# First attention of a two-layer decoder kernel: rows transposed and queries copied earlier in its first two turns, row scatters issued ahead of square roots in its last turns

## The chip, the core and the metric

The kernel runs on one core of a Trainium2 chip. A core has five engines that work side by side, each through its own instructions in the order in which they are written: TensorE (PE in the profile, with its weight loads as PEld), VectorE (DVE), ScalarE (ACT), GpSimd (POOL) and SyncE (SP), which here only issues DMAs. They wait for each other through semaphores. The metric is the device time of one launch in microseconds (us), and smaller is better.

## What is computed

The reference has four parts: cross-attention with 16 heads and folded weights, a mixture of 64 experts of which each token takes 8, a second attention with 32 small heads, and a quantised feed-forward layer. The change touches the first attention and the sending of its rows to the experts.

```
x = x + _L0_xattn_ref(_layernorm(x), ctx_512, Wq, w_kc_q, w_kc_kv, W_qr, W_kr, Wo)
x = x + _L0_ffn_ref(_layernorm(x), gate_w, wg, wu, wd)      # 64 experts, top 8, 64 rows each
x = x + _L1_xattn_ref(_layernorm(x), ctx_512, ctx_512)
x = x + _L1_ffn_ref(_layernorm(x), w_gate, w_up, w_down)

# inside the first attention, for each of 16 batches of 128 rows:
scores = einsum('bhsr,bhlr->bhsl', q_r, k_r)
attn = softmax(scores)
ctx_c = einsum('bhsl,bld->bhsd', attn, kv_rope)
```

## The kernel before, in words

**Tiling.** There are 16 blocks (B = 16) of 128 rows of 256 numbers. All of X stays on the core. Ahead of the first attention the weights are multiplied together once, into N (rows to queries, all 16 heads) and V (contexts to the output).

**The turns of the first attention.** Each engine has a function `attend(b, ...)`, called for b from -3 or -2 up to 17 or 18. A turn works on several blocks at once. In turn b the queries and scores of block b+1 are made, the softmax of block b is finished, block b-1 gets its contexts and projection, block b-2 is routed to its experts, and on POOL the rows of block b-3 are sent. The helper `turn_has` says which of these exist. The turns from 4 to 11 (on ACT from 6) stand in a hardware loop, and the others are written out.

**One block's path.** DVE takes the variance (`stats`, L924 to L927), POOL the reciprocal root (`root`, L1619), DVE normalises the rows (`normed`, L931), PE transposes them into bank 7 (`turn_rows`, L495), and ACT copies that to xnT (`rows_turned`, L1383). PE then makes the queries into banks 4 and 5 (`queries`, L505), ACT copies them to qT, which is a part of MID (`queries`, L1390), and PE makes the scores in two halves q of 8 heads (`scores`, L517; banks 0 and 1 for the one half, 2 and 3 for the other). DVE takes the maxima (`maxima`, L952), ACT the 16 exponentials, 8 for each half (`exps`, L1396), DVE multiplies by the reciprocal sums (`normalise`, L944 and L945). PE transposes these into banks 4 and 5 (`turn_probs`, L533), which DVE copies for one bank (`probs_turned`, L936) and ACT for the other (L1403). Then come the contexts (L544), ACT's copy of them (L1407), and the projection (`project`, L556), which DVE adds to X (`add_attention`, L940).

**The routing.** The added block gets variance and root again (`rstd2`, POOL L1645), DVE writes the normalised row (`route_normed`, L961), PE transposes it and makes the logits of the gate (L565, L574), DVE picks 8 experts and works out the places (`choose`, `weigh`, `places`, L966 to L1016). POOL then sends each row to its 8 places in DRAM with 8 indirect DMAs (`scatter`, L1635). It issues four of them after the root of the turn and four at the turn's end. A scatter of block b waits for `row_ready` and `idx_ready` of that block.

**What follows.** After the last turns, DVE and ACT fill KZ, the key parts of the second attention (L1116, L1118, L1480), PE transposes them (L640), DVE and ACT copy them (L1122, L1484), and SP stores them (`turned`, L354). Among these stores SP issues the weights of the experts (L325, L326). Only then does SP issue the first reads of the experts' rows (`rows_in`, L361), behind a wait for all scatters. Also of use: `cleared` (SP L330) blanks `sent`, the target of the scatters, and POOL waits for that ahead of turn 2.

**What sets the order.** Nothing but the written order of the functions and the semaphores: each engine takes its next instruction when what it waits for is there.

Of the kernel before, what the change touches and what calls it, by code (L numbers as in the profile page):

```python
# [14 lines left out]
B, S, D, DC = 16, 128, 256, 64  # L15
# [56 lines left out]
def build(nc, x, ctx, fold, gate_t, wgu, wd, w1, w2, consts, out):  # L72
    es = ExitStack()
    with es:
# [339 lines left out]
        def _(pe):  # L414
# [173 lines left out]
            def attend(b, r):  # L588

                u = r % 2  # L590
                ask, back, rows, route = turn_has(b, 1, -1, 2, -2)
                if ask:
                    queries(b + 1, 1 - u)
                if back:
                    turn_probs(b - 1, 1 - u, 0, ask)
                if route:
                    route_rows(b - 2, (r + 2) % 4)
                if ask:
                    scores(b + 1, 1 - u, 0)
                if back:  # L600
                    turn_probs(b - 1, 1 - u, 1, ask)
                if route:
                    route_logits(b - 2)
                if back:
                    contexts(b - 1, 1 - u)
                if ask:
                    scores(b + 1, 1 - u, 1)
                if route:
                    route_places(b - 2, u)
                if back:  # L610
                    project(b - 1, 0)
                if rows:
                    turn_rows(b + 2, u)
                if back:
                    project(b - 1, 1)
# [273 lines left out]
        def _(dve):  # L889
# [129 lines left out]
            def attend(b, r):  # L1019

                u, s = r % 2, (r + 2) % 4
                added, cur, first, rows, back, ask = turn_has(b, -2, 0, 3, 2, -1, 1)
                if added:
                    add_attention(b - 2)
                    dve.wait_ge(x1_ready, b - 1)
                    hold(dve)
                    stats(b - 2, 2, var2_ready)
                if cur:
                    normalise(b, u, 0)
# [10 lines left out]
                if back:  # L1040
                    probs_turned(b - 1, 1)
                if rows:
                    normed(b + 2, u)
# [290 lines left out]
        def _(act):  # L1334
# [82 lines left out]
            def attend(b, u):  # L1417

                ask, back, rows, routed = turn_has(b, 1, -1, 2, -2)
                if ask:  # L1420
                    queries(b + 1, 1 - u)
                if back:
                    probs_turned(b - 1, 0)
# [12 lines left out]
                if routed:  # L1436
                    route_exp(b - 2, u)
                if ask:
                    exps(b + 1, 1 - u, 1, 0)
                if rows:  # L1440
                    rows_turned(b + 2, u)
# [145 lines left out]
        def _(pool):  # L1587
            ch = Chain(pool, pool_own)
            half = DC // 2
# [36 lines left out]

            def scatter(b, r, half):

                if half == 0:
                    pool.wait_ge(row_ready, b + 1)  # L1630
                    hold(pool)
                    pool.wait_ge(idx_ready, b * 2 + 2)
                    hold(pool)
                for k in range(TOPK // 2 * half, TOPK // 2 * (half + 1)):
                    nc.gpsimd.indirect_dma_start(  # L1635
# [3 lines left out]
            def attend(b, r):  # L1639

                u, s = r % 2, (r + 1) % 4
                added, first, key, cur, placing = turn_has(b, -2, 3, 2, 0, -3)
                if added:
                    pool.wait_ge(var2_ready, b - 1)
                    nc.gpsimd.tensor_tensor(rstd[:, 2, :], veps[:, 2, :], negroot[:, :],  # L1645
                                            ALU.pow).then_inc(rstd2_ready, 1)
                if placing:
                    scatter(b - 3, s, 0)
                if first:
# [8 lines left out]
                if placing:  # L1658
                    scatter(b - 3, s, 1)

# [189 lines left out]
```

## Time and profile before

| | us |
|---|---|
| median of 3 runs | 730.52 |
| lowest and highest of the 3 | 726.79, 730.73 |
| the profiled execution | 723.92 |
| its span, first to last instruction | 722.1 |

| engine | busy us | share of the span |
|---|---|---|
| PE | 545.0 | 75% |
| DVE | 472.1 | 65% |
| ACT | 404.4 | 56% |
| POOL | 346.6 | 48% |

The page cuts the span into 40 equal slices of 18 us and gives the busy tenths of each engine in them, and with PEclk the clock that TensorE was granted. The folding of the weights fills the first 40 us, the turns of the first attention the stretch from 40 to about 320, the experts that from 350 to 457, and the second attention and the last layer the rest. No engine is busy for the whole span, so a stage is to be read from what each of its waits ends on. Mean granted clock of TensorE over the span is 0.924 of 2.4 GHz.

### The profile page before, as it was taken

What the parts mean: (1) busy time and instruction counts of PE and PEld (TensorE: products, weight loads), DVE (VectorE), ACT (ScalarE), POOL (GpSimd) and SP (SyncE); (2) the same over time, 40 slices, a digit from 0 to 9 for tenths busy, and PEclk for the clock granted to TensorE, in tenths of its full rate; (3) what the DMA queues carried; (4) which work ended last, traced back from release to release, by engine and by line L of the source; (5) the groups of instructions that cost most, each with busy time, mean ns of one, the idle gap of its engine ahead of it and who ended that gap; (6) DMA issues with size and microseconds to landing.
All of it is one profiled execution on the core that took longest, in us unless ns stands there. A gap on an engine that the chain in (4) does not pass through costs nothing.

```text
span 722.1 us, 14195 instructions
## 1 busy us (share of the span) xinstructions
PE 545.0 (75%) x4162; PEld 383.2 (53%) x4162; DVE 472.1 (65%) x1380; ACT 404.4 (56%) x1092; POOL 346.6 (48%) x462
## 2 busy tenths in 40 slices
PE   5967989999999997744377773078787777868886
PEld 4856767778777775534233441044344344425554
DVE  1143577777877788652143454188898898859995
ACT  1244776786667665233122331048787777867886
POOL 3410136665766655674034566565455543234441
PEclk9987999999999999877689898559999999999999
DMA  9779952211100000058999766532221200000011
GB/s 334 280 223 208 330 189 81 76 45 43 35 20 10 10 14 18 9 139 276 284 298 295 173 120 99 136 100 70 81 71 54 78 22 11 1 1 16 29 36 37
DMA packets 57712, 78.56 MB, mean 109 GB/s; under 512 B 10851, under 2 KB 45181, under 8 KB 57536
## 3 DMA queue, kind: packets, MB, share of 16 engines
q1 hardware_dynamic: 46912, 68.44, 31.4%
q0 software_dynamic: 10752, 9.51, 6.8%
q8 instruction: 26, 0.43, 0.3%
q14 instruction: 22, 0.18, 0.1%
HBM read 49.27 MB, written 44.38 MB: 130 GB/s over the span
## 4 chain that ended last, share of the span: by engine, by line
issue 32%; PE 17%; POOL 17%; DVE 16%; DMA 14%; ACT 2%; DVEq 1%; POOLq 1%; SPq 0%; ACTq 0%
POOL sent L1635 13%; DMA summed<-OS,SI 13%; DVE nm L1144 4%; PE PS L505 2%; PE PS L724 2%; PE PS L757 2%; PE PS L742 2%; PE PS L454 1%; ACT P L1396 1%; PE PS L435 1%; DVE RD L1152 1%; PE PS L765 1%; DMA FAB<-fold 1%; DVE xq L1223 1%; PE PS L733 1%
## 5 line engine op out<-in xcount | busy, mean ns | idle before, releaser
L1635 POOL DMA_INDIRECT sent<-XR,where x128 | 135.2, 1056 | 39.9 <-issue 39.3
L1396 ACT ACTIVATE P<-PS,nmx 128x128 f32<-128x128 f32 x256 | 91.1, 382 | 18.0 <-DVE nmx L952 18.0
L1681 POOL DMA_INDIRECT summed<-OS,SI x32 | 49.9, 1559 | 68.3 <-issue 28.7
L1144 DVE TENSOR_REDUCE nm<-PS 128x8 f32<-128x1024 f32 x64 | 77.6, 1217 | 3.2 <-PE PS L724 2.7
L1517 ACT ACTIVATE P<-PS 128x512 f32<-128x512 f32 x128 | 72.7, 598 | 11.4 <-PE PS L742 9.1
L505 PE MATMUL PS<-xnT,NV 128*128 128x128 f32 x512 | 65.1, 290 | 8.4 <-ACT xnT L1383 8.4
L505 PEld LDWEIGHTS PS<-xnT,NV 128*128 128x128 f32 x512 | 63.9, 205 | 10.5 <-ACT xnT L1383 8.7
L556 PE MATMUL PS<-NV,MID 128*128 128x256 f32 x256 | 61.4, 385 | 0.0
L1619 POOL TENSOR_TENSOR rstd<-veps,negroot 128x1 f32<-128x1 f32 x48 | 27.7, 576 | 67.4 <-DVE veps L927 46.5
L742 PE MATMUL PS<-WOW 120*128 120x512 bf16 x128 | 47.3, 392 | 13.6 <-ACT P L1517 11.0
L1396 ACT ACTIVATION_READ_ACCUMULATOR P<-PS,nmx 128x1 f32 x256 | 56.4, 220 | 0.0
L952 DVE TENSOR_REDUCE nmx<-PS 128x4 f32<-128x512 f32 x64 | 41.0, 683 | 14.0 <-PE PS L517 13.7
L1501 ACT COPY WOW<-PS 96x1024 bf16<-96x1024 bf16 x32 | 32.0, 1003 | 31.2 <-PE PS L707 31.2
L556 PEld LDWEIGHTS PS<-NV,MID 128*128 128x128 f32 x256 | 46.5, 191 | 5.1
L533 PE MATMUL PS<-CO,P 128*128 128x128 f32 x256 | 37.3, 284 | 8.4 <-ACT MID L1390 6.4
L724 PE MATMUL PS<-WOW 96*128 96x256 bf16 x256 | 41.5, 289 | 1.6 <-ACT WOW L1501 1.2
L1106 DVE COPY OS<-PS 128x256 f32<-128x256 f32 x32 | 13.6, 424 | 42.1 <-DMA summed<-OS,SI 30.8
L1403 ACT COPY MID<-PS 128x512 f32<-128x512 f32 x32 | 18.7, 585 | 39.2 <-PE PS L533 39.2
L707 PE MATMUL PS<-identb,FAB 128*96 128x128 bf16 x256 | 21.7, 234 | 24.3 <-POOL FAB L1720 24.3
L945 DVE TENSOR_TENSOR P<-P,rden 128x1024 f32<-128x1024 f32 x32 | 39.2, 1225 | 1.1
L1645 POOL TENSOR_TENSOR rstd<-veps,negroot 128x1 f32<-128x1 f32 x16 | 10.1, 632 | 60.5 <-DVE veps L927 60.5
L544 PE MATMUL PS<-MID,VD 128*64 128x512 f32 x128 | 31.9, 616 | 8.9 <-issue 8.3
(230 smaller groups left out, 1287.6 us busy)
## 6 DMA issues: line engine op xcount, KB each, us to landing
NV<-summed SPq DMA_DIRECT2D x32, 256.0 KB, 3.1
sent<-XG SPq DMA_DIRECT2D x1, 5136.0 KB, 31.8
XG<-sent SPq DMA_DIRECT2D x32, 160.5 KB, 5.3
summed<-YS SPq DMA_DIRECT2D x1, 4224.0 KB, 31.0
WOW<-wgu SPq DMA_DIRECT2D x10, 384.0 KB, 4.1
turned<-KKA SPq DMA_DIRECT2D x16, 192.0 KB, 3.6
WOW<-turned SPq DMA_DIRECT2D x16, 192.0 KB, 2.4
WOW<-fold SPq DMA_DIRECT2D x3, 992.0 KB, 15.3
```

The lines of the kernel that those rows point to most:

```text
L505: last = mm(bank[4 + q][:, p * 128:p * 128 + 128], N[:, c, q * 4 + p, :], xnT[:, u, c, :], start=(c == 0), stop=(c == 1))
L533: last = nc.tensor.transpose(bank[4 + par][:, p * 128:p * 128 + 128], P[:, u, q * 8 + par * 4 + p, :], identf)
L556: last = mm(bank[6][:, 0:D], cT[:, q, p * 128:p * 128 + 128], V[:, q * 4 + p, :], start=(q + p == 0), stop=(q * 4 + p == NP0 - 1))
L724: last = mm(bank[j % 2 * 2 + g // 2][:, g % 2 * 256:g % 2 * 256 + 256], QT[0:KR1, u, j // 2, g, j % 2, :], KT[0:KR1, r, 2 * j:2 * j + 2, : ...
L742: mm(bank[4 + kv % 2], KT[0:KM1, r, kv, :], QT[0:KM1, u, kv // 4, :, kv // 2 % 2, :], start=True, stop=True).then_inc(b_psum, 1)
L945: nc.vector.tensor_tensor(P[:, u, q * 8:q * 8 + 8, :], P[:, u, q * 8:q * 8 + 8, :], rden[:, u, q * 8:q * 8 + 8].unsqueeze(2).to_broadcast( ...
L952: ins = nc.vector.tensor_reduce(nmx[:, u, q * 8 + k * 4:q * 8 + k * 4 + 4], bank[q * 2 + k][:, :].rearrange("p (h l) -> p h l", h=4), AX.X ...
L1144: nc.vector.tensor_reduce(nm[:, j * 8:j * 8 + 8], PS[:, j % 2 * 2:j % 2 * 2 + 2, :].rearrange("p a (k t) -> p (a k) t", t=128), AX.X, ALU. ...
L1396: ins = nc.scalar.activation(P[:, u, h, :], bank[h // 4][:, (h % 4) * 128:(h % 4) * 128 + 128], ACT.Exp, bias=nmx[:, u, h:h + 1], accum_ou ...
L1517: nc.scalar.activation(PE1[:, kv, :], bank[4 + kv % 2], ACT.Exp, scale=SCALE1).then_inc(e_ready, 1)
L1635: nc.gpsimd.indirect_dma_start(sent, bass.IndirectOffsetOnAxis(ap=where[:, r, k:k + 1], axis=0), XR[:, r, :], None, bounds_check=E * CAP - ...
L1681: nc.gpsimd.indirect_dma_start(summed[j % 2], bass.IndirectOffsetOnAxis(ap=SI[:, j:j + 1], axis=0), OS[:, j % RING, :], None, bounds_check ...
```

## The change

Two things are written in another order. No instruction is added, removed or changed in size.

**The first turns.** In turns -1 and 0 (`filling`), PE's `turn_rows(b + 2)` stands right behind `queries(b + 1)` instead of at the turn's end. DVE's `normed(b + 2)` stands ahead of `normalise` and the maxima. ACT's `rows_turned(b + 2)` stands ahead of the exponentials, and ACT's copy of the queries of block b+2, until now the first thing of the next turn, stands between the two halves of the exponentials of block b+1.

**The last turns.** POOL's four indirect DMAs of block 13 that stood behind the root of block 14 in turn 16 are now ahead of it, so that all eight are issued in a row. In turn 17 two of those of block 14 are ahead of the root of block 15.

```diff
@@ PE, attend
+                filling = isinstance(b, int) and b in (-1, 0)
                 if ask:
                     queries(b + 1, 1 - u)
+                if filling:
+                    turn_rows(b + 2, u)
@@
-                if rows:
+                if rows and not filling:
                     turn_rows(b + 2, u)
@@ DVE, attend
+                if filling:
+                    normed(b + 2, u)
                 if cur:
                     normalise(b, u, 0)
@@
-                if rows:
+                if rows and not filling:
                     normed(b + 2, u)
@@ ACT, attend
-                if ask:
+                filling = isinstance(b, int) and b in (-1, 0)
+                if ask and not (isinstance(b, int) and b in (0, 1)):
                     queries(b + 1, 1 - u)
+                if filling:
+                    rows_turned(b + 2, u)
@@
+                if filling:
+                    queries(b + 2, u)
                 if ask:
                     exps(b + 1, 1 - u, 1, 0)
-                if rows:
+                if rows and not filling:
                     rows_turned(b + 2, u)
@@ POOL
-            def scatter(b, r, half):
-                if half == 0:
+            def scatter(b, r, first, last):
+                if first == 0:
                     pool.wait_ge(row_ready, b + 1)
...
-                for k in range(TOPK // 2 * half, TOPK // 2 * (half + 1)):
+                for k in range(first, last):
@@ POOL, attend
+                before = {B: TOPK // 2, B + 1: 2}.get(b, 0) if isinstance(b, int) else 0
+                if before:
+                    scatter(b - 3, s, 0, before)
                 if added:
                     pool.wait_ge(var2_ready, b - 1)
...
-                if placing:
-                    scatter(b - 3, s, 0)
+                if placing and before < TOPK // 2:
+                    scatter(b - 3, s, before, TOPK // 2)
```

What stands in a row on **ACT** in turns -1 and 0. L1383 (then L1389) copies transposed rows to xnT, L1390 (L1396) the queries to MID, L1396 (L1402) is one exponential. Before:

```order
L1383 COPY xnT<-PS 128x256
L1390 COPY MID<-PS 128x512 x2
L1396 ACTIVATE P,den<-PS,nmx 128x128 x12
L1383 COPY xnT<-PS 128x256
L1396 ACTIVATE P,den<-PS,nmx 128x128 x4
L1390 COPY MID<-PS 128x512 x2
```

And in the changed kernel:

```order
L1389 COPY xnT<-PS 128x256
L1396 COPY MID<-PS 128x512 x2
L1389 COPY xnT<-PS 128x256
L1402 ACTIVATE P,den<-PS,nmx 128x128 x8
L1396 COPY MID<-PS 128x512 x2
L1402 ACTIVATE P,den<-PS,nmx 128x128 x8
```

The copy of the next block's rows has moved from behind 12 exponentials to ahead of all 16, and the copy of the next block's queries from behind all 16 to behind 8.

On **PE** in the same turns, L495 is the transpose of the rows, L505 the queries, L517 the scores. Before:

```order
L505 MATMUL PS<-xnT,NV 128x128 x16
L517 MATMUL PS<-KK,MID 128x128 x16
L495 MATMUL PS<-CO,xn 128x128 x2
L505 MATMUL PS<-xnT,NV 128x128 x16
L517 MATMUL PS<-KK,MID 128x128 x16
```

And in the changed kernel:

```order
L505 MATMUL PS<-xnT,NV 128x128 x16
L495 MATMUL PS<-CO,xn 128x128 x2
L517 MATMUL PS<-KK,MID 128x128 x16
L505 MATMUL PS<-xnT,NV 128x128 x16
L495 MATMUL PS<-CO,xn 128x128 x2
```

The transpose now stands ahead of the scores, with one block's queries between it and the scores of the block after.

On **POOL** in turns 16 and 17, L1645 (then L1659) is the root of a routed block, L1635 (L1646) one indirect DMA, and L1657 (L1671) the last copy of VD, in turn 15. Before:

```order
L1657 COPY VD<-KR 128x64
L1635 DMA sent<-XR,where 4096x321 x4
L1645 TENSOR_TENSOR rstd<-veps,negroot 128x1
L1635 DMA sent<-XR,where 4096x321 x8
L1645 TENSOR_TENSOR rstd<-veps,negroot 128x1
L1635 DMA sent<-XR,where 4096x321 x16
```

And in the changed kernel:

```order
L1671 COPY VD<-KR 128x64
L1646 DMA sent<-XR,where 4096x321 x8
L1659 TENSOR_TENSOR rstd<-veps,negroot 128x1
L1646 DMA sent<-XR,where 4096x321 x6
L1659 TENSOR_TENSOR rstd<-veps,negroot 128x1
L1646 DMA sent<-XR,where 4096x321 x14
```

Four of the DMAs of block 13 have crossed the root of block 14, and two of block 14 have crossed that of block 15.

## Rows read from the trace of the kernel before

**Rows 1.** Chain that ended last, 36 to 90 us: start, length, what.

```profile
47.06 4.29 ACT P L1396 x24
51.35 0.27 ACT xnT L1383
```

**Rows 2.** Timeline of PE, first turns: start, length, instruction, idle before and releaser.

```profile
44.52 2.06 PE L517 MATMUL PS<-KK,MID 64*128 64x128 f32 x32
...
51.66 6.21 PE L505 MATMUL PS<-xnT,NV 128*128 128x128 f32 x32 [3.82 <-ACT xnT L1383]
...
75.79 1.94 PE L544 MATMUL PS<-MID,VD 128*64 128x512 f32 x8 [1.01 <-issue]
...
82.53 3.73 PE L505 MATMUL PS<-xnT,NV 128*128 128x128 f32 x32
```

**Rows 3.** Timeline of ACT, a copy of queries in the first turns.

```profile
42.84 0.58 ACT L1390 COPY MID<-PS 128x512 f32<-128x512 f32 x1 [2.21 <-PE PS L505]
```

**Rows 4.** Timeline of DVE, first turns.

```profile
45.73 1.29 DVE L952 TENSOR_REDUCE nmx<-PS 128x4 f32<-128x512 f32 x2 [4.98 <-PE PS L517]
...
53.28 1.23 DVE L945 TENSOR_TENSOR P<-P,rden 128x1024 f32<-128x1024 f32 x1
...
55.21 0.15 DVE L927 TENSOR_SCALAR veps<-mv 128x1 f32<-128x1 f32 x1
59.02 1.29 DVE L952 TENSOR_REDUCE nmx<-PS 128x4 f32<-128x512 f32 x2 [3.65 <-PE PS L517]
...
71.81 0.69 DVE L936 COPY MID<-PS 128x512 f32<-128x512 f32 x1 [4.01 <-PE PS L533]
```

**Rows 5.** Stretches of half a us: busy times; granted clock is third from the end.

```profile
49.50:50.00 0.50, 0.00 (x0) 0.00 (x0) 0.01 (x1) 0.50 (x5) 0.00 (x0) 0.85 1.09 388
...
56.50:57.00 0.50, 0.50 (x6) 0.50 (x5) 0.00 (x0) 0.00 (x0) 0.00 (x0) 0.82 1.11 205
```

**Rows 6.** DMA issued by SP in its timeline, the clearing of `sent`.

```profile
44.17 0.59 SPq L330 DMA_DIRECT2D sent<-XG  x1
```

**Rows 7.** DMA issues: KB each, us from issue to landing.

```profile
sent<-XG SPq DMA_DIRECT2D x1, 5136.0 KB, 31.8
```

**Rows 8.** Timeline of POOL, last turns.

```profile
302.11 0.57 POOL L1645 TENSOR_TENSOR rstd<-veps,negroot 128x1 f32<-128x1 f32 x1 [3.00 <-DVE veps L927]
303.00 1.04 POOL L1635 DMA_INDIRECT sent<-XR,where  x1 [0.32 <-issue]
304.35 0.98 POOL L1635 DMA_INDIRECT sent<-XR,where  x1 [0.30 <-issue]
...
320.22 2.42 POOL L1635 DMA_INDIRECT sent<-XR,where  x1 [0.30 <-issue]
...
335.72 0.97 POOL L1635 DMA_INDIRECT sent<-XR,where  x1 [0.31 <-issue]
```

**Rows 9.** Timeline of DVE, last turns.

```profile
299.21 0.16 DVE L1016 SCALAR_TENSOR_TENSOR where<-code,none 128x8 int32<-128x8 f32 x1
299.29 1.09 DVE L1078 TENSOR_SCALAR W<-WOW 128x1792 bf16<-128x1792 f32 x1
...
302.72 0.41 DVE L961 TENSOR_SCALAR XR<-X,mv,rstd 128x256 f32<-128x256 f32 x1 [0.69 <-POOL rstd L1645]
...
320.05 1.34 DVE L1116 MEMSET MID<- 128x1536 uint32 x1 [0.27 <-issue]
```

**Rows 10.** Timeline of PE, last turns.

```profile
289.14 0.69 PE L565 MATMUL PS<-CO,XR 128*128 128x128 f32 x2 [4.08 <-DVE XR L961]
...
293.82 2.81 PE L544 MATMUL PS<-MID,VD 128*64 128x512 f32 x8
...
303.18 0.44 PE L565 MATMUL PS<-CO,XR 128*128 128x128 f32 x2 [1.98 <-DVE XR L961]
...
307.29 3.69 PE L556 MATMUL PS<-NV,MID 128*128 128x256 f32 x16
```

**Rows 11.** Timeline of SP: the first reads of the experts' rows.

```profile
345.87 2.21 SPq L361 DMA_DIRECT2D XG<-sent  x4
```

More of the change, by code:

```diff
@@ L1419, in attend @@
                 ask, back, rows, routed = turn_has(b, 1, -1, 2, -2)
-                if ask:
+                filling = isinstance(b, int) and b in (-1, 0)
+                if ask and not (isinstance(b, int) and b in (0, 1)):
                     queries(b + 1, 1 - u)
+                if filling:
+                    rows_turned(b + 2, u)
                 if back:
@@ L1658, in attend @@
                 if placing:
-                    scatter(b - 3, s, 1)
+                    scatter(b - 3, s, TOPK // 2, TOPK)
             attend(-3, 1)
```

## Prediction

> **What bounds the kernel now.** I read the chain of waits first, since the page's shares of busy time mix six stages. Between 40 and 65 us it runs, block after block, from the scores over 12 of a block's 16 exponentials (4.29 us) to ACT's copy of the next block's rows and from there to PE's queries [rows 1]. The copy itself is short, it only stands late in ACT's row. PE pays for it twice over. It idles 3.82 us ahead of the queries, and the queries then take 6.21 us where the same 32 passes take 3.73 later on [rows 2]. The windows of half a us say why: the granted clock fell to 0.50 (1.2 GHz) near 49.85, while PE had nothing to do, and was back at full speed (2.4 GHz) only near 56.7 [rows 5]. So this stretch is a latency chain, and any shortening of it should move the whole attention forward, since from 82.5 on PE works almost without a pause.
>
> At the other end I looked for who waits for whom. The root of block 14 starts at 302.11, when its variance is there, and DVE waited 0.69 us for it before it wrote the row, PE 1.98 us [rows 8 to 10]. So DVE, POOL and PE are a latency chain there too. The scatters end near 336.7 [rows 8], but SP asks for the experts' rows only at 345.87 [rows 11], because key stores and weights are ahead of that in its queue. The wait for the scatters there costs nothing and has about 7 us to spare (9 less some 2 for landing). What does set 345.87 goes back over the key copies to DVE's fill of KZ at 320.05 [rows 9], which follows the last block's routing.
>
> **The first turns, step by step.** All durations are from the first four groups [rows 1 to 4]. The scores of block 0 started at 44.52; the transpose now ahead of them costs 0.2 to 0.4, so maxima begin near 46.0 and exponentials at 47.3. An exponential takes 4.29 / 12 = 0.36 with its accumulator, 8 of them 2.8, so the first half ends at 50.1. PE meanwhile has the scores done at 46.8 and makes the queries of block 1 at once, to 50.5 at 3.73, beneath the exponentials. ACT copies them (two at 0.58) until 51.2 and ends the second half at 54.0. DVE normalises that half (1.23, and 1.4 with the reciprocal ahead of it), takes the variance of block 3 (0.9, from 54.5 to 55.36 before) and reaches the maxima of block 1 at 56.3. They stood at 59.02: a gain of **2.7 us** for this block. The next late thing is DVE, which keeps the finished scores waiting.
>
> Block 1: exponentials from 57.6, first half to 60.4. PE started the queries of block 2 at 55.1, when the second half of the scores could be made, and has them at 58.9. ACT copies them until 61.5 and ends the exponentials at 64.2. DVE normalises to 65.6 and copies the first transposed probabilities until 66.3; that copy ended at 72.5 (71.81 + 0.69). Variance 0.9, maxima 1.3 and the second copy 0.7 put the contexts of block 0 at 69.1. They stood at 75.79: **6.7 us** gained, and maxima, exponentials and the queries of block 3 shift by the same 6.7, since from here the orders are the same.
>
> What could cut this is the clock. In the new order PE pauses 2.2 us (51.8 to 54.0), 2.1 us (58.9 to 61.0) and 3.3 us (63.1 to 66.4), where it had two pauses of 3.82. Before, such a pause was followed by queries 2.5 us longer than at full clock (6.21 - 3.73). The last pause lies near those in length, with little work between it and the one ahead, and what follows it, contexts and scores, is on the chain. I take one fall, **+2.5 us**; the bounds are none (0) and two falls (+5.0). Net of the first part: 6.7 - 2.5 = **4.2 us** gained, between 1.7 and 6.7.
>
> POOL's wait for the clearing of `sent` doesn't bind: issued at 44.17, it lands 31.8 later, at 76.0 [rows 6, 7], and POOL first needs it behind the variance of the projected block 0. That projection ended where the queries of block 3 start, 82.53 - 6.7 = 75.8, and DVE's addition (0.4) and variance (0.9) come behind it: 77.1. Cover left is 1.1 us, and beyond a gain of 7.8 it would cap. SP is moved past nothing.
>
> **The last turns, step by step.** The places of block 13 are there at 299.37 [rows 9]. The four moved DMAs can start about 0.3 later, at 299.7. They follow each other 1.28 to 1.35 us apart [rows 8], so four last 5.2, and the root of block 14 starts at 304.9 instead of 302.11: **+2.8 us**. POOL had idled 3.00 us ahead of it, so the DMAs use that idle time, but their row is longer than it. Behind the root wait DVE (row of block 14, copies of turned probabilities), and behind DVE PE with the transposes of block 15, its contexts and its projection. Nothing covers that: 302.72, 303.18 and 307.29 [rows 9, 10] all move by 2.8.
>
> If one takes a scatter's own length, 0.97, the four last 3.9 and the delay is 1.5. The Trainium skill (Perfetto Trace Analysis, GPSIMD Engine Instruction) says to time GpSimd instructions by the distance of their starts and not by the reported span; that gives the 2.8, and the trace agrees, as the root after eight scatters starts where the last ends and 0.3 lies between all of them.
>
> The first moved DMA runs beside DVE's cast of 1.09 us at 299.29 [rows 9]. One such neighbour, at 320.22 beside DVE's fill from 320.05, took 2.42 instead of 0.97 [rows 8]. So 0 to 1.4 more; I take 0, as the cast ends at 300.4, when the DMA would end anyway. The Trainium skill (SBUF — State Buffer, two separate sides) has this as a rule against the change: while DVE runs an operation in a two-port mode, GpSimd cannot write descriptors for its DMAs, so one ends only a little after DVE does. The row at 320.22 agrees with it.
>
> The pause of PE grows too, from 1.98 to 4.8 us. After the shorter one the contexts took full-speed time; after one of 4.08 us a turn earlier they took 2.81 instead of 1.94 [rows 2, 10], and the transposes and logits ahead of them lost as well. The contexts lost 0.9 there; the turned probabilities, 1.0 at full speed, would lose as much, and logits and the start of the projection the rest of the 2.5 that rows 2 give. I take **+2.4**, bounds 0 and +3.6 (most of the projection's 3.7 at half speed as well). The last part is then 2.8 + 2.4 = **+5.2 us**, bounds 1.5 and 7.8.
>
> The two DMAs moved ahead of the root of block 15 cost between 0 and 2.6 (two starts). They start when block 14's places are there, while PE is still at block 15's projection (307.29 + 3.69, shifted by 2.8 at least), and the variance follows that by 1.3, so I take 0; a clock that falls delays the projection and hides them the more, so the dear ends don't add. The scatters end near 336.7 as before or a little earlier, inside SP's 7 us of cover, and bring nothing.
>
> **The sum.** -6.7 + 2.5 + 2.8 + 2.4 = +1.0 us on the profiled execution, 723.92 to 724.9. That execution lies 6.6 below the median of the runs, more than any term here, so I don't take it alone as the base. The mean of the four times shown is 728.0, and the forecast **729.0 us**.
>
> **The rivals.** (a) *The clock holds at both ends.* Then -6.7 + 2.8 = -3.9 on 728.0 (the base here and below): 724.1. For it: after the pause of 1.98 us the work ran at full clock [rows 10]. Against: 4.8 us is longer than the 3.82 and the 4.08 after which it was slow. (b) *Only the last part's delay is hidden*, because SP is slowed by weights and stores rather than by DVE's fill: then -4.2, 723.8. For it: SP's queue, not the scatters, holds 345.87. Against: these stores wait for the copies, and the weights ahead of them for the last block's x, which is delayed alike. (c) *Slower: the root behind the scatters decides.* Its place is turn 16; the price is 2.8 + 3.6 + 1.4 = 7.8 against a first part worth 4.2 or less, so +3.6 or more: 731.6 to 734.1 (first part worth 1.7). It decides from a delay of block 14's root of over 4 us, the clock's fall with it. For it: both engines are visibly in a chain; against: it needs the dear end of each price. (d) *The reordering does nothing at the start*, because DVE, not ACT, keeps each block: DVE already sets 56.3 in my walk. Then only the last part stays, +5.2 or 733.2; against it, the copy of the queries no longer stands behind 16 exponentials, which holds whatever DVE does.
>
> **How the numbers follow.** Forecast (the two parts cancel to within 3.6 us) 0.56. (a) and (b) together 0.29, (c) 0.10, (d) 0.05. 0.5% is 3.6 us, about what a measurement of this kernel can tell from no change. Faster by more: (a), (b), 0.29. Slower by more: (c), (d), 0.15. Same: 0.56. The range takes (a) and (b) less the 2 us by which runs of one kernel scatter, 722.0, and (c) at its middle with the same, 734.5.
>
> **What would show it.** In the new profile the queries of block 1 start near 46.8 and those of block 2 near 55.1; the contexts of block 0 at 69 to 72; the granted clock falls once between 60 and 75. Near the last turns the root of block 14 stands directly behind the fourth scatter with no idle time, DVE's row of block 14 waits for it about 3.5 us, PE's pause there is over 4 us, and contexts behind it take 2.5 us or more. SP's first read of experts' rows still follows stores and weights, with no wait for scatters. I would be wrong if the distance from the first queries of block 3 to DVE's fill of KZ didn't grow, or if the scatters set SP's read.

## The result, and the profile after

| | before | after |
|---|---|---|
| median of 20 runs each, us | 726.57 | 730.16 |
| lowest to highest | 721.87 to 731.0 | 726.48 to 733.43 |
| the profiled execution | 723.92 | 732.71 |
| mean granted clock in it | 0.924 | 0.899 |

The ratio is 1.0048, with a 95% interval of 1.0031 to 1.0066: the change makes the kernel slower by 3.6 us. The forecast was +1.0 us, called no change. The time lies inside the range, the size of the loss is that of the slower rivals. The forecast had drawn the line of "no change" at 0.5%; the measured 0.48% lies just inside that line, but twenty runs of each kernel tell it from nothing.

The two profiled executions differ by 8.8 us, because that of after lies near the slow end of its runs and that of before near the fast end of its own. Only 4.2 us of it are there at SP's first read of the experts' rows (350.09 against 345.87). The rest arises in the experts and behind them, where the two kernels are written alike. The traces are therefore used for stretches and waits, and the runs for what something is worth in the end. Gains and losses in us are worked out from the ratio, which is not quite that of the two medians.

**The start.** PE's timeline after the change (start, length, instruction, idle before it and who ended that):

```profile
44.70 2.06 PE L517 MATMUL PS<-KK,MID 64*128 64x128 f32 x32
46.68 3.84 PE L505 MATMUL PS<-xnT,NV 128*128 128x128 f32 x32
...
61.04 1.06 PE L533 MATMUL PS<-CO,P 128*128 128x128 f32 x8 [2.02 <-ACT MID L1396]
...
66.42 1.23 PE L533 MATMUL PS<-CO,P 128*128 128x128 f32 x8 [3.23 <-DVE MID L939]
69.02 3.68 PE L544 MATMUL PS<-MID,VD 128*64 128x512 f32 x8 [1.37 <-POOL VD L1671]
...
78.14 3.73 PE L505 MATMUL PS<-xnT,NV 128*128 128x128 f32 x32
```

These rows answer to [rows 2]. The queries of block 1 now lie beneath the exponentials and take 3.84 us instead of 6.21. The queries of block 3 begin at 78.14, before at 82.53: 4.4 us gained. The contexts of block 0 take 3.68 us, 1.94 before. The windows of 2 us say why (busy times of the engines, granted clock third from the end):

```profile
65.00:67.00 2.00, 0.58 (x6) 0.61 (x7) 1.82 (x5) 0.00 (x0) 0.00 (x0) 1.00 1.11 201
67.00:69.00 2.00, 0.65 (x5) 0.27 (x4) 2.00 (x5) 1.23 (x5) 0.97 (x3) 0.55 1.10 163
...
71.00:73.00 2.00, 2.00 (x6) 0.39 (x5) 0.00 (x0) 1.97 (x10) 0.00 (x0) 0.50 1.03 200
73.00:75.00 2.00, 2.00 (x19) 1.83 (x18) 0.52 (x1) 0.50 (x2) 0.00 (x0) 0.75 1.05 257
```

The clock fell to 1.2 GHz once, just after 67, behind the pauses of 2.02 and 3.23 us, and came back near 74.

**The last turns.** POOL's timeline, which answers to [rows 8]:

```profile
296.28 0.99 POOL L1646 DMA_INDIRECT sent<-XR,where  x1 [1.74 <-DVE where L1019]
...
300.13 0.97 POOL L1646 DMA_INDIRECT sent<-XR,where  x1 [0.30 <-issue]
301.12 0.60 POOL L1659 TENSOR_TENSOR rstd<-veps,negroot 128x1 f32<-128x1 f32 x1
...
312.74 0.97 POOL L1646 DMA_INDIRECT sent<-XR,where  x1 [5.96 <-DVE where L1019]
315.61 0.98 POOL L1646 DMA_INDIRECT sent<-XR,where  x1 [1.90 <-issue]
316.60 0.58 POOL L1659 TENSOR_TENSOR rstd<-veps,negroot 128x1 f32<-128x1 f32 x1
```

DVE's, for [rows 9]:

```profile
295.34 1.09 DVE L1084 TENSOR_SCALAR W<-WOW 128x1792 bf16<-128x1792 f32 x1
296.57 0.42 DVE L943 TENSOR_TENSOR X<-X,PS 128x256 f32<-128x256 f32 x1
...
297.93 0.15 DVE L930 TENSOR_SCALAR veps<-mv 128x1 f32<-128x1 f32 x1
...
301.75 0.47 DVE L964 TENSOR_SCALAR XR<-X,mv,rstd 128x256 f32<-128x256 f32 x1 [3.66 <-POOL rstd L1659]
...
313.14 0.42 DVE L943 TENSOR_TENSOR X<-X,PS 128x256 f32<-128x256 f32 x1 [1.27 <-PE PS L556]
...
314.50 0.15 DVE L930 TENSOR_SCALAR veps<-mv 128x1 f32<-128x1 f32 x1
317.22 0.47 DVE L964 TENSOR_SCALAR XR<-X,mv,rstd 128x256 f32<-128x256 f32 x1 [2.57 <-POOL rstd L1659]
...
324.37 1.34 DVE L1122 MEMSET MID<- 128x1536 uint32 x1 [0.27 <-issue]
```

And PE's, for [rows 10]:

```profile
302.28 0.44 PE L565 MATMUL PS<-CO,XR 128*128 128x128 f32 x2 [4.94 <-DVE XR L964]
302.97 1.94 PE L533 MATMUL PS<-CO,P 128*128 128x128 f32 x8 [0.25 <-DVE MID L939]
...
305.59 3.68 PE L544 MATMUL PS<-MID,VD 128*64 128x512 f32 x8
...
317.75 0.69 PE L565 MATMUL PS<-CO,XR 128*128 128x128 f32 x2 [4.64 <-DVE XR L964]
```

The variance of block 14 is there at 298.08 (297.93 + 0.15), its root waits for four DMAs until 301.12. So DVE waits 3.66 us for the root instead of 0.69, PE pauses 4.94 us instead of 1.98, and all that follows is slow. In the next turn the same happens at block 15: variance at 314.65 (314.50 + 0.15), root at 316.60. Two DMAs stand ahead of it, the second of them issued only at 315.61. From DVE's addition of block 14 to its fill of KZ it was 19.53 us before and is 27.80 now.

The reads of the experts' rows, in SP's timeline, follow the fill of KZ at the same distance as before (25.7 us, before 25.8), so nothing of the delay is hidden up to there:

```profile
350.09 0.95 SPq L361 DMA_DIRECT2D XG<-sent  x2
```

I split the stretch in two. The first half, "14 to 15", goes from the addition of block 14 to that of block 15. The second, "15 to fill", goes from there to the fill of KZ. All starts are DVE's, of L943 and L1122 or the same statements under other numbers.

| kernel | 14 to 15 | 15 to fill | sum |
|---|---|---|---|
| before | 10.50 | 9.03 | 19.53 |
| after | 16.57 | 11.23 | 27.80 |
| fill_only | 10.51 | 9.02 | 19.53 |
| fill_warm | 10.48 | 9.80 | 20.28 |
| fill_warm_all | 10.50 | 9.04 | 19.54 |
| scatter_only | 14.71 | 11.37 | 26.08 |
| scatter16 | 16.08 | 9.42 | 25.50 |
| scatter17 | 10.51 | 12.32 | 22.83 |
| scatter16x8 | 20.36 | 8.54 | 28.90 |
| scatter_warm | 13.53 | 10.58 | 24.11 |
| after_warm | 13.52 | 10.58 | 24.10 |
| rows_only | 12.10 | 9.45 | 21.55 |
| rows_warm | 10.51 | 9.04 | 19.55 |

The rest of this document explains this table and the start.

### The profile page after: what moved, and what is told of

Its sections match the earlier page's. It is cut to its first block, busy times and chain, and to the rows that moved or that the text cites. A ratio compares the mean times of both kernels' runs of the same rounds, so it can differ in the third digit from the quotient of the medians.

```text
span 730.9 us, 14195 instructions
## 1 busy us (share of the span) xinstructions
PE 556.7 (76%) x4162; PEld 385.8 (53%) x4162; DVE 471.9 (65%) x1380; ACT 403.6 (55%) x1092; POOL 346.2 (47%) x462
## 3 DMA queue, kind: packets, MB, share of 16 engines
q1 hardware_dynamic: 46912, 68.44, 31.1%
## 4 chain that ended last, share of the span: by engine, by line
PE 35%; issue 23%; DVE 18%; DMA 14%; POOL 4%; ACT 4%; DVEq 1%; SPq 0%; POOLq 0%; ACTq 0%
DMA summed<-OS,SI 13%; PE PS L544 5%; DVE nm L1150 4%; PE PS L505 4%; PE PS L556 4%; PE PS L517 4%; PE PS L533 3%; PE PS L727 2%; PE PS L760 2%; PE PS L745 2%; POOL sent L1646 1%; PE PS L454 1%; PE PS L435 1%; PE PS L768 1%; ACT P L1402 1%
## 5 line engine op out<-in xcount | busy, mean ns | idle before, releaser
L1646 POOL DMA_INDIRECT sent<-XR,where x128 | 134.7, 1052 | 47.2 <-issue 38.9
L1402 ACT ACTIVATE P<-PS,nmx 128x128 f32<-128x128 f32 x256 | 91.0, 380 | 21.0 <-DVE nmx L955 20.9
L505 PE MATMUL PS<-xnT,NV 128*128 128x128 f32 x512 | 60.1, 276 | 0.8 <-ACT xnT L1389 0.8
L505 PEld LDWEIGHTS PS<-xnT,NV 128*128 128x128 f32 x512 | 59.0, 192 | 2.6 <-issue 0.8
L1630 POOL TENSOR_TENSOR rstd<-veps,negroot 128x1 f32<-128x1 f32 x48 | 27.7, 577 | 61.2 <-DVE veps L930 40.4
L1402 ACT ACTIVATION_READ_ACCUMULATOR P<-PS,nmx 128x1 f32 x256 | 56.0, 219 | 0.0
L544 PE MATMUL PS<-MID,VD 128*64 128x512 f32 x128 | 36.1, 687 | 9.3 <-issue 7.3
L517 PEld LDWEIGHTS PS<-KK,MID 64*128 64x128 f32 x512 | 31.6, 191 | 17.3 <-issue 17.1
```

The costliest lines, as they stand in the source:

```text
L505: last = mm(bank[4 + q][:, p * 128:p * 128 + 128], N[:, c, q * 4 + p, :], xnT[:, u, c, :], start=(c == 0), stop=(c == 1))
L517: last = mm(bank[q * 2 + par][:, p * 128:p * 128 + 128], qT[64 * par:64 * par + 64, u, q * 4 + p, :], KK[64 * par:64 * par + 64, u, :], st ...
L544: last = mm(bank[4 + q][64 * par:64 * par + 64, :], VD[:, u, :], PT[:, q * 2 + par, :], start=True, stop=True)
L1402: ins = nc.scalar.activation(P[:, u, h, :], bank[h // 4][:, (h % 4) * 128:(h % 4) * 128 + 128], ACT.Exp, bias=nmx[:, u, h:h + 1], accum_ou ...
L1646: nc.gpsimd.indirect_dma_start(sent, bass.IndirectOffsetOnAxis(ap=where[:, r, k:k + 1], axis=0), XR[:, r, :], None, bounds_check=E * CAP - ...
```

## The experiments

All edits are shown against the changed kernel. Where `keep` is called, PE makes extra products of a 128x128 identity into a free part of a bank. Nobody reads them. Each kernel ran beside runs of the kernel before on the same chip.

### Each half alone

**fill_only**: the first turns as changed, the scatters as before.

```diff
-                before = {B: TOPK // 2, B + 1: 2}.get(b, 0) if isinstance(b, int) else 0
+                before = {}.get(b, 0) if isinstance(b, int) else 0
```

> The change's first part alone, the last turns as before. Theory (each part acts on its own, the scatters cost more than the start gives): in the new profile the queries of block 3 begin 4.4 us earlier than before (78.14 beside 82.53), nothing later takes that back, so 4 to 5 us faster than before, ratio 0.994. Rival (the start's gain is lost before the experts begin, in a steady loop that some transfer paces): ratio 1.000, with DVE's fill of KZ where it was.

Measured: 722.69 against 726.0 us, ratio 0.9949 (0.9926 to 0.9972), a gain of 3.7 us, a little under the 4 to 5 expected. The stretch between the scores of block 0 and the queries of block 3 shrank from 38.0 to 32.4 us, again with a fall of the clock in the last pause (contexts of 3.30 us) and here with one more before it (queries of block 2 5.07 us instead of 3.84).

**scatter_only**: the scatters as changed, the first turns as before (`filling = False` on the three engines).

```diff
-                filling = isinstance(b, int) and b in (-1, 0)
+                filling = False
-                if ask and not (isinstance(b, int) and b in (0, 1)):
+                if ask:
                     queries(b + 1, 1 - u)
```

> The change's second part alone. Theory: root of block 14 behind four DMAs +3.0, TensorE at 1.2 GHz after the longer pause +3.1, root of block 15 behind two DMAs +1.5, small products at 1.2 GHz +0.7, sum 8.3 against the profiled execution; since other executions of the kernel before lose some of the clock there too, 6 to 8 us slower on the median, ratio 1.009 to 1.011. Rival (the second part costs nothing, as the key stores and weights in SP's queue hide it, and the loss comes from elsewhere): ratio 1.000.

Measured: 734.62 against 726.0, ratio 1.0121 (1.0097 to 1.0146), a loss of 8.8 us, a little over the 6 to 8 expected. In POOL's timeline the root starts where the eighth DMA ends, and SP's first read stays at the old distance from the fill of KZ (25.9 us):

```profile
305.76 0.97 POOL L1646 DMA_INDIRECT sent<-XR,where  x1 [0.30 <-issue]
306.74 0.59 POOL L1659 TENSOR_TENSOR rstd<-veps,negroot 128x1 f32<-128x1 f32 x1
```

SP's timeline:

```profile
354.15 2.16 SPq L361 DMA_DIRECT2D XG<-sent  x4
```

So the halves work against each other and each does nearly its share: -0.51% and +1.21% give +0.70%, the whole gave +0.48% (0.31 to 0.66), which the intervals of the two allow.

### Which of the moved DMAs costs

**scatter16** moves only the four of turn 16, **scatter17** only the two of turn 17. Both have the first turns as before.

```diff
-                before = {B: TOPK // 2, B + 1: 2}.get(b, 0) if isinstance(b, int) else 0
+                before = {B: TOPK // 2}.get(b, 0) if isinstance(b, int) else 0     # scatter16
+                before = {B + 1: 2}.get(b, 0) if isinstance(b, int) else 0         # scatter17
```

> Only the four DMAs of turn 16 are moved ahead of the root of block 14; the start and turn 17 are as before. Theory: it carries most of the loss, +3.0 of waiting and some 3 of clock behind PE's pause of 4.9 us, and block 15's root starts as soon as its variance is there: 5 to 7 us slower than before, ratio 1.007 to 1.010, against 1.0121 for both moves. Rival (turn 17's two DMAs do the damage): 1.003 or less.

> Only the two DMAs of turn 17 are moved ahead of the root of block 15. Theory: the prediction took 0 for them. In the traces of both kernels with the move, POOL waited for block 14's places, sat 1.90 us between the two DMAs, and started the root about 2 us after the variance. Without turn 16's move the places of block 14 come earlier against that variance, but the scatters of block 13 end only just before it, so the two add their 2.6 to 3.5 us in full: 3 to 4.5 us slower, ratio 1.004 to 1.006. Rival (hidden under the projection): 1.000.

Measured: scatter16 730.97 against 725.59, ratio 1.0087 (1.0056 to 1.0118). scatter17 728.05, ratio 1.0034 (1.0008 to 1.006). Scatter16 came out as expected, scatter17 a little below the 3 to 4.5 us expected. The two DMAs of turn 17, which I had put at nothing in the prediction, cost some 2.5 us by themselves, and the difference between scatter_only and scatter16 is as large (1.0121 against 1.0087), though there the intervals overlap. POOL's timeline of scatter17:

```profile
313.28 0.97 POOL L1646 DMA_INDIRECT sent<-XR,where  x1 [0.30 <-issue]
314.56 0.98 POOL L1646 DMA_INDIRECT sent<-XR,where  x1 [0.30 <-issue]
315.55 0.59 POOL L1659 TENSOR_TENSOR rstd<-veps,negroot 128x1 f32<-128x1 f32 x1
```

and DVE's:

```profile
312.36 0.15 DVE L930 TENSOR_SCALAR veps<-mv 128x1 f32<-128x1 f32 x1
316.18 0.47 DVE L964 TENSOR_SCALAR XR<-X,mv,rstd 128x256 f32<-128x256 f32 x1 [3.66 <-POOL rstd L1659]
```

The variance is there at 312.51, the root starts at 315.55. The two moved DMAs did not start when the places of block 14 were there. They stood behind the backlog of block 13's eight, which POOL works off one every 1.28 us up to about 313. Counted from its addition the root is 2.55 us later than before (4.54 against 1.99). In the whole change there is no backlog, as POOL idled 5.96 us ahead of them. But there the first began 0.86 us after the places (311.88), POOL sat 1.90 us between it and the second, and the root was 1.47 us later than before (3.46 from the addition).

**scatter16x8** moves all eight of block 13 ahead of the root of block 14, and none in turn 17. The first turns are as before.

```diff
-                before = {B: TOPK // 2, B + 1: 2}.get(b, 0) if isinstance(b, int) else 0
+                before = {B: TOPK}.get(b, 0) if isinstance(b, int) else 0
-                    scatter(b - 3, s, TOPK // 2, TOPK)
+                    scatter(b - 3, s, max(before, TOPK // 2), TOPK)
```

> First part undone; in turn 16 all eight DMAs of block 13 stand ahead of the root of block 14 (the change: four), none in turn 17. Theory: the root's delay goes to the time in full, eight DMAs at 1.28 are 10.2 instead of 5.1, so the root starts 7.8 to 8.1 later than before and the time grows by that and by the clock's 3: 10 to 12 us, ratio 1.014 to 1.017. Rival (hidden behind SP's queue up to some length): no more than scatter_only, 1.010 or less.

Measured: 734.72 against 726.0, ratio 1.0126 (1.01 to 1.0153). That is the same as scatter_only, so less than I expected. POOL's timeline:

```profile
311.21 0.60 POOL L1659 TENSOR_TENSOR rstd<-veps,negroot 128x1 f32<-128x1 f32 x1
323.51 0.55 POOL L1659 TENSOR_TENSOR rstd<-veps,negroot 128x1 f32<-128x1 f32 x1 [11.69 <-DVE veps L930]
```

The root of block 14 is late by a further 5.1 us, if each is counted from its addition (9.65 against 4.54), and "14 to 15" grows by 5.65. But POOL is then idle when the variance of block 15 comes, and "15 to fill" is 2.8 us shorter. The stretch is 2.8 us longer than scatter_only's, and on medians even that is gone. In the traces it goes behind SP's first read: that read is 10.6 us later than in before (356.50 against 345.87), the span only 8.2 us longer (730.3 against 722.1). In scatter_only the two are 8.3 and 8.0. So a rival of this run, that a long delay is hidden in part, is not ruled out; but in after the part behind the read is 4.6 us longer, so one execution of each can't tell hiding from chance. What the run does show is the mechanism up to the root: its delay follows the number of DMAs ahead of it, at 1.28 us each.

### What the clock costs

**scatter_warm**: scatter_only with extra products in PE's two pauses of turns 16 and 17, ahead of `route_rows`.

```diff
+                if isinstance(b, int) and b == 16:
+                    keep(18, 0, 0)
+                if isinstance(b, int) and b == 17:
+                    keep(17, 0, 0)
                 if route:
                     route_rows(b - 2, (r + 2) % 4)
```

> The second part alone, and in PE's two long pauses of turns 16 and 17 stand 18 and 17 extra products of the identity with itself into a bank that nobody reads (some 4 us each). Theory: the clock stays at 2.4 GHz through the contexts and the projection of block 15, which takes about 3.8 (3.1 and 0.7) off scatter_only: 3 to 5 us slower than before, contexts at 1.94 instead of 3.68. Rival (all of the loss is waiting, the clock adds nothing): the same as scatter_only.

Measured: 731.9 against 726.0, ratio 1.0084 (1.0057 to 1.0111). That is a loss of 6.1 us where 3 to 5 were expected, and 2.7 us less than scatter_only's, with intervals that overlap. PE's timeline, L591 being the extra products:

```profile
300.80 4.18 PE L591 MATMUL PS<-CO 128*128 128x128 f32 x36
305.86 0.44 PE L565 MATMUL PS<-CO,XR 128*128 128x128 f32 x2 [0.88 <-DVE XR L973]
306.55 1.06 PE L533 MATMUL PS<-CO,P 128*128 128x128 f32 x8 [0.25 <-DVE MID L948]
...
308.01 1.94 PE L544 MATMUL PS<-MID,VD 128*64 128x512 f32 x8
```

Behind the extra products all runs at 2.4 GHz, and "14 to 15" is 13.53 us. Against before that is the root's delay alone, 3.0 us. What lies above it in the other kernels is the clock: 3.0 us in after (contexts 3.68), 2.6 in scatter16 (contexts 3.32) and 1.2 in scatter_only, where the contexts took only 1.97. How much of the fall lands on the chain differs from one execution to the next.

**fill_warm**: fill_only with extra products in the pauses of turns 0 and 1. **fill_warm_all** has them in turns 15 to 17 as well, in turn 15 behind a wait of PE for the last exponentials.

```diff
+                if isinstance(b, int) and b == 0:
+                    keep(8, 6, 320)
                 if ask:
                     scores(b + 1, 1 - u, 1)
...
+                if isinstance(b, int) and b == 1:
+                    keep(13, 6, 320)
                 if back:
                     turn_probs(b - 1, 1 - u, 1, ask)
```

> The first part alone, with extra products of the identity (8 in turn 0 ahead of the second half of the scores, 13 in turn 1 ahead of the second half of the turned probabilities) that fill PE's pauses and are read by nobody. Theory: the clock no longer falls there, contexts of block 0 take 1.94 instead of 3.68 and the queries of block 3 start at 75.8 instead of 78.1: 2 to 2.5 us faster than the first part alone (ratio 0.9949), so near 0.992. Rival (the start's remaining time is the chain over DVE and ACT, not the clock): no change against 0.9949.

> As fill_warm, and also in PE's pauses of turns 15, 16 and 17 (15, 7 and 10 extra products), the last turns' order as before. Theory: the clock holds through the projection of block 14 too, where the profiled execution of before lost about 2.4 us, and others at 301 as well: 2 to 4 us below fill_warm, ratio near 0.988. Rival: the experts' start is bound by something that doesn't move with it, ratio as fill_warm.

Measured: fill_warm 720.51 against 725.59, ratio 0.9925 (0.9897 to 0.9953), fill_warm_all 719.84, ratio 0.9918 (0.9889 to 0.9946). The contexts of block 0 are back at full speed in fill_warm:

```profile
63.32 3.17 PE L591 MATMUL PS<-CO 128*128 128x128 f32 x26
...
69.23 1.94 PE L544 MATMUL PS<-MID,VD 128*64 128x512 f32 x8 [1.53 <-POOL VD L1680]
...
75.97 3.73 PE L505 MATMUL PS<-xnT,NV 128*128 128x128 f32 x32
```

By the ratio it is 0.24% better than fill_only, 1.7 us against a forecast price of 2.5; the intervals of the two overlap. fill_warm_all came out as fill_warm, and not near the 0.988 expected. Its products of turn 15 did not hold the clock, so the run doesn't test what a held clock would be worth there. A pause of 1.62 us came between them and the turned probabilities:

```profile
284.36 1.06 PE L533 MATMUL PS<-CO,P 128*128 128x128 f32 x8 [1.62 <-DVE MID L955]
...
286.07 3.25 PE L544 MATMUL PS<-MID,VD 128*64 128x512 f32 x8
```

**after_warm**: the whole change with the extra products of both ends, in turns 0, 1, 15, 16 and 17.

> The whole change, with extra products of the identity in all of PE's long pauses: turns 0, 1, 15, 16, 17 (8, 13, 15, 18 and 17). Theory: what is left of the last part is waiting alone, 3.0 in turn 16 and 2.2 in turn 17, against a start worth 6.5 and the clock held in turn 15: 2 to 4 us faster than before, ratio 0.995 to 0.998, so the clock decides the sign of the change. Rival (the last part's loss is all waiting): still slower than before, 1.003 or more.

Measured: 725.17 against 725.42, ratio 0.9992 (0.9973 to 1.0011), between the two expectations. PE's contexts in turn 16:

```profile
303.49 1.94 PE L544 MATMUL PS<-MID,VD 128*64 128x512 f32 x8
```

The ratio is 0.56% below that of the change itself, about 4 us. So the falls of the clock that the products take away cost about as much as the whole loss of 3.6 us. Not all of them need come from the change: the contexts of turn 15, 2.81 us in before and 3.51 in after, take 2.31 here (and 2.30 in rows_only below, which has no products). Even without these falls the change gains nothing that can be measured, since the delays of the two roots are still there (3.0 and 1.6 us in the table, 4.6 together), against the 5.4 that fill_warm gains at the start.

### Which part of the first half is worth having

**rows_only**: the rows are turned early, but ACT copies the queries where it did before, behind all 16 exponentials. The scatters are as before.

```diff
-                if ask and not (isinstance(b, int) and b in (0, 1)):
+                if ask:
                     queries(b + 1, 1 - u)
...
-                if filling:
-                    queries(b + 2, u)
```

> A piece of the first part alone: the rows of the next block are normalised, transposed and copied early, but ACT copies the queries of block b+2 where it did before, behind all 16 exponentials; the last turns as before. Theory: DVE gets the second half's exponentials 1.1 us sooner and starts the maxima of block 1 near 55.4 instead of 56.2, and the contexts of block 0 near 68, but PE pauses 3.3 and 4 us, so the clock falls twice and takes 2 to 3 us: the same as the first part alone within 1.5 us, ratio 0.993 to 0.997. Rival (ACT's early copy of the queries carries the gain): 0.998 to 1.000.

Measured: 718.16 against 725.42, ratio 0.990 (0.9865 to 0.9936). This beats both kernels, and by more than I expected. From the scores of block 0 to the queries of block 3 it takes 29.6 us (before 38.0, after 33.4). PE's timeline:

```profile
54.08 3.17 PE L517 MATMUL PS<-KK,MID 64*128 64x128 f32 x32 [2.72 <-ACT MID L1396]
57.18 4.30 PE L505 MATMUL PS<-xnT,NV 128*128 128x128 f32 x32
63.45 1.06 PE L533 MATMUL PS<-CO,P 128*128 128x128 f32 x8 [1.96 <-ACT MID L1396]
...
65.96 1.97 PE L533 MATMUL PS<-CO,P 128*128 128x128 f32 x8
68.06 2.10 PE L544 MATMUL PS<-MID,VD 128*64 128x512 f32 x8
...
74.96 3.73 PE L505 MATMUL PS<-xnT,NV 128*128 128x128 f32 x32
```

The scores of block 1 are made in one piece and later (54.08). In exchange nothing stands between the halves of the exponentials, where ACT's copy costs 1.10 to 1.16 us in the changed kernel (ACT's timeline of after):

```profile
49.98 1.16 ACT L1396 COPY MID<-PS 128x512 f32<-128x512 f32 x2
...
60.27 1.10 ACT L1396 COPY MID<-PS 128x512 f32<-128x512 f32 x2
```

DVE gets the second half of block 1 sooner: it copies the first turned probabilities at 64.24, 18.9 us after the scores of block 0 began, where it was 20.9 in after (65.59). PE's pause of 3.23 us ahead of the second ones is gone. The clock still falls twice, but little of it lands on the chain: with the clock held, in rows_warm below, the stretch is only 0.5 us shorter. The first fall makes the scores of block 1 slow (3.17 instead of 2.06) and the queries a little (4.30). The second makes the second turned probabilities slow (1.97 instead of 1.09) and is over early in the contexts, which take 2.10 us. In the table rows_only loses 2.0 us to before with no scatter moved. That too is a fall of the clock, with contexts of 3.55 us in turn 16, and in spite of it no kernel here has a lower median.

**rows_warm**: rows_only with extra products ahead of `turn_probs(b - 1, 1 - u, 0, ask)` in turns 0 and 1.

```diff
+                if isinstance(b, int) and b == 0:
+                    keep(12, 6, 320)
+                if isinstance(b, int) and b == 1:
+                    keep(15, 6, 320)
                 if back:
                     turn_probs(b - 1, 1 - u, 0, ask)
```

> As rows_only, with 12 and 15 extra products of the identity in PE's pauses of turns 0 and 1. Theory: the clock holds there, contexts of block 0 near 68, 1 us earlier than with the whole first part and its pauses filled (69.2, ratio 0.9925): ratio near 0.991. Rival (ACT's early copy is worth more than it costs): 0.994 or more.

Measured: 718.64, ratio 0.9909 (0.9879 to 0.9938), with a stretch of 29.1 us. It is no better than rows_only; there is hardly a fall left on the chain to be saved. With the clock held in both, this stretch is still 2.0 us shorter than in fill_warm (31.1), so in the traces about that much is the order itself and not the clock. The ratios of this pair (0.9909 and 0.9925) don't tell them apart.

## Why the prediction was wrong

**The start held, step by step.** ACT was through the first half of the exponentials at 49.98 (forecast 50.1), the maxima of block 1 began at 56.21 (56.3), DVE's first copy of turned probabilities ended at 66.27 (66.3) and the contexts began at 69.02 (69.1). One fall of the clock was forecast at 2.5 us; the contexts alone lost 1.74 and the scores behind them 0.64. The forecast gain was 4.2 us, the trace has 4.4, and the runs of fill_only give 3.7. POOL's wait for the clearing did not bind. Rival (d) falls.

**The root of block 14** was forecast 2.8 us late. It was 2.96 late, counted from the addition of block 14 (4.55 against 1.59 us). Two small things in it cancel. The first moved DMA started 0.85 us after its places were there (295.27 + 0.16), where I had 0.3, and the four take 4.84 us up to the root, three distances and one length, where I had 5.2. The late start is not the doing of DVE's cast of 1.09 us, which runs beside it from 295.34: in turn 17, with nothing on DVE at that time, the first DMA also starts 0.86 us after its places. So the 0 for that neighbour was right: the DMA took 0.99 us. The rule of the Trainium skill (SBUF — State Buffer, two separate sides), by which GpSimd can't write descriptors while DVE runs in a two-port mode, is not seen to cost anything beside this cast, by the same rows of the two starts.

**That nothing hides the delay** held: the distance from the fill of KZ to SP's first read stayed between 25.3 and 26.9 us in all runs. Rival (b) falls.

**The clock in turn 16** was forecast at 2.4 us, and in after it cost 3.0 (6.07 more in "14 to 15", of which 3.0 is the delay that scatter_warm isolates). Mis-sized, but within its bounds.

**The step that failed is "I take 0" for the two DMAs ahead of the root of block 15.** I argued that they start when the places of block 14 are there, and that the projection and variance of block 15 come later anyway. The order of events was as I said: places at 311.88, variance at 314.65, 2.77 us between them. Two DMAs at the rate of [rows 8] (1.28 + 0.97) with a start 0.3 late need 2.6 and would just have fitted. They took 4.72 (311.88 to 316.60), because the first starts 0.86 late and 1.90 us lie between the two instead of 0.30. The trace of before could have said so. The prediction read that "0.3 lies between all of them", but between the first two DMAs of the same block POOL's timeline of before has 1.55 us:

```profile
313.78 1.04 POOL L1635 DMA_INDIRECT sent<-XR,where  x1 [0.18 <-issue]
316.37 0.99 POOL L1635 DMA_INDIRECT sent<-XR,where  x1 [1.55 <-issue]
```

A cover of 0.2 us was no cover, and I had not worked it out. Where the places are early, as in scatter17, the backlog of block 13 takes their part. The turn cost 2.2 us (11.23 against 9.03): 1.5 for the root, and 0.7 for transposes and logits at half speed behind a pause of 4.64 us. scatter17 puts this step by itself at 0.34%, 2.5 us. My bounds had it, 0 to 2.6, but I argued that the dear end doesn't add to the others, and it does. With 2.2 in place of the 0 the forecast sum is +3.2 us, and +3.6 was measured.

**The sum.** The last part came to 8.3 us in the stretch (6.07 + 2.20), forecast 5.2, with 7.8 as its dearest end. In the runs of scatter_only it is 1.21%, 8.8 us, with an interval from 7.0 to 10.6. Its profiled execution lies 8.0 us above that of before. Of these 6.55 are in the stretch (26.08 against 19.53), and 1.7 are there already when the queries of block 3 begin (84.27 against 82.53): 0.9 ahead of the scores of block 0, and the rest in queries that were slower still (6.78 and 6.68 us against 6.21 and 6.39). That part is written alike in both kernels, so I put it down to the spread of executions; no run separates it. With -3.7 the halves give +5.1, and measured were +3.6.

So what happened is the size of rival (c) at its cheap end (+3.6), to which I gave 0.10, but not by its condition. I had put the point from which it decides at a delay of block 14's root of over 4 us. It was 3.0, and the second root did the rest. Rival (a), the clock holds, was forecast 3.9 us below before; after_warm comes near that case, as it has no fall of the clock in turns 0, 1, 16 or 17, and lies 0.6 us below (0.9992). Of the 3.3 us between the two the second root is 1.6, and the start, which gave 5.4 in fill_warm instead of 6.7, another 1.3.

**The base.** The three runs shown had a median of 730.5, twenty runs one of 726.57. The forecast stood on 728.0, 1.4 us too high, and its change of +1.0 was 2.6 us too small. The two errors cancel in part, so that the time of 729.0 came within 1.2 us of 730.16 by luck, with the change itself missed.

## What to carry to other kernels

An operation on one number can be the most urgent in an engine's queue. Four DMAs of 1.28 us moved ahead of it fit into idle time of 3.0 us only in part, and the rest is paid by every engine behind it. Where TensorE waits at the end of such a chain, a longer pause can be paid twice, once as the wait and once as half speed in what comes after it. Before two such operations are called covered, read from the trace of before how far apart these very two stand. When something is to be made earlier, move only what is late: the rows alone gained 1.0%, and with the copy of the queries put between the halves of the exponentials half of that was left, though the two intervals overlap a little.

## What the runs showed of the hardware

- An indirect DMA that waits for places starts 0.85 to 0.86 us after they are written (after, both turns); one that follows another mostly starts 0.30 after its end.
- Between the first and the second DMA of block 14 POOL sat 1.90 us in after, scatter_only, scatter_warm and after_warm, but 0.30 in scatter17, where it came to them with a backlog. In before it was 1.55, in scatter16 1.82, with the root of block 15 ahead of the first. Between the first two of block 13 it was 0.30. The cause is open.
- Products that nobody reads held the clock in turns 1, 16 and 17, and that was worth 4 us in all: contexts of 1.94 us instead of 3.68. In turn 15 3.5 us of them did not hold it, with a pause of 1.62 us behind (contexts 3.25); in fill_warm a pause of 1.53 us between the turned probabilities and the contexts did no harm. The length of the pause alone doesn't tell the cases apart.
- The clock's price varies between executions of like kernels: the contexts of turn 16 took 3.68, 3.32 and 1.97 us behind pauses of 4.94, 5.18 and 4.89 us (after, scatter16, scatter_only), 2.56 behind one of 10.21 (scatter16x8), and 3.55 behind one of 2.13 (rows_only), where before has 1.94 behind 1.98.
